# One-hot marks of the plain sum passes: one VectorE comparison in place of nine ScalarE activations

## The diff under test

In both sum passes the marks are made by VectorE: one comparison for equality of all lanes with the eight places of each slot, 128x1024 float32, both operands read from SBUF with broadcasts. VectorE makes the marks of three batches first, and then, in each step, waits until the batch that last held the buffer has been summed, makes the marks of the batch three ahead, and adds the products. ScalarE has nothing to do in g1e, and in g2e only the copies of `Beforehand`.

```diff
--- before.py
+++ after.py
@@ -1910,10 +1910,9 @@
         m = Memory(nc, stack, stage)
         rows = spare[:, 0:RING * 8 * width].rearrange("p (r k n) -> p r k n", k=8, n=width)
         onehot = [m.sb(f"onehot{b}", [P, 8, P]) for b in range(MARKS)]
-        distance = m.sb("distance", [P, 8, P], F16)
         ps_u = [m.ps(f"ps_u{b}", [P, 8 * width]) for b in range(AHEAD)]
         s_rows = [[m.sem(f"rows{r}_{h}") for h in range(2)] for r in range(RING)]
-        s_onehot, s_summed, s_added, s_distance = (m.sem(x) for x in ("onehot", "summed", "added", "distance"))
+        s_onehot, s_summed, s_added = (m.sem(x) for x in ("onehot", "summed", "added"))
         early = None if beforehand is None else beforehand(m)
 
         def window_at(t, ahead):
@@ -1963,25 +1962,27 @@
 
                 batches(pe, step)
 
-            @block.scalar
-            def _(act):
-                def mark(t):
-                    wait(act, s_onehot, t)
-                    for k in range(8):
-                        act.activation(distance[:, k, :], c.lane[:, :], ACT.Abs, scale=-1.0, bias=order.place[:, t * 8 + k:t * 8 + k + 1]).then_inc(s_distance, 1)
-                    act.wait_ge(s_distance, t * 8 + 8)
-                    wait(act, s_summed, t - MARKS + 1)
-                    act.activation(onehot[t % MARKS][:, :, :], distance[:, :, :], ACT.Relu, scale=-1.0, bias=1.0).then_inc(s_onehot, 1)
-                    if window_at(t, MARKS) is not None:
-                        early.copy(act, window_at(t, MARKS))
-
-                batches(act, mark)
+            if early is not None:
+                @block.scalar
+                def _(act):
+                    def copied(t):
+                        if window_at(t, MARKS) is not None:
+                            early.copy(act, window_at(t, MARKS))
+
+                    batches(act, copied)
 
             @block.vector
             def _(dve):
                 windows = Windows(nc, order, mybir.EngineType.DVE, -8, U)
 
+                def mark(t):
+                    if t < NBT:
+                        wait(dve, s_summed, t - MARKS + 1)
+                        dve.tensor_tensor(onehot[t % MARKS][:, :, :], bc(c.lane[:, :].rearrange("p (k e) -> p k e", k=1), [P, 8, P]),
+                                          bc(order.place[:, t * 8:t * 8 + 8].rearrange("p (k e) -> p k e", e=1), [P, 8, P]), ALU.is_equal).then_inc(s_onehot, 1)
+
                 def step(t):
+                    mark(t + MARKS - 1)
                     if t == 0:
                         return
                     dve.wait_ge(s_summed, t)
@@ -1992,6 +1993,8 @@
                     if window_at(t, 2) is not None:
                         early.keep(dve, window_at(t, 2))
 
+                for t in range(MARKS - 1):
+                    mark(t)
                 batches(dve, step, NBT + 1, windows)
 
 
```

## What the kernel has to compute

```python
def gcn_conv(x, src, dst, W, b, n):       # L3
    h = x @ W
    ...
    norm = dinv[s] * dinv[d]
    msg = h[s] * norm[:, None]
    out = jax.ops.segment_sum(msg, d, num_segments=n)
    return out + b
...
x = gcn_conv(x, src, dst, W1, b1, n)      # 256 -> 128, pass g1e
x = jax.nn.relu(batch_norm(x, g1, be1))
x = gcn_conv(x, src, dst, W2, b2, n)      # 128 -> 64, pass g2e
```

## The kernel as it stood

| | us |
|---|---|
| median of 3 runs | 8,611.87 |
| lowest, highest | 8,606.48, 8,623.87 |
| span of the profiled execution | 10,477.8 |
| GpSimd busy in the profiled execution | 5,883.9 (56%) |
| TensorE busy | 6,140.8 (59%) |
| VectorE busy | 5,793.3 (55%) |
| ScalarE busy | 4,585.5 (44%) |

### Its profile

The page is one execution under the profiler, slowest core; times in us unless marked ns, Lnnn a source line. Parts: engine busy times, 40 slices in busy tenths (PEclk is TensorE's granted clock), DMA queues, the critical chain, the costliest instruction groups (busy, mean ns, idle before and its releaser), DMA issues. The chain is left out here.

```text
span 10477.8 us, 141291 instructions
## 1 busy us (share of the span) xinstructions
PE 6140.8 (59%) x34499; PEld 4258.3 (41%) x34499; DVE 5793.3 (55%) x17252; ACT 4585.5 (44%) x14176; POOL 5883.9 (56%) x6036
## 2 busy tenths in 40 slices
PE   6777566666455665565555567888874332334435
PEld 5445343344433333343333335555553222333434
DVE  8997566666555555564545567989882212211113
ACT  7986222222344444443222226777763323223332
POOL 7995455554444444425666615666655666466664
PEclk9998666666566666677666688888886555555556
DMA  2332333332222232223333325666641111111111
GB/s 60 116 115 88 99 95 95 95 95 82 64 63 63 64 77 62 63 67 102 107 105 107 107 88 165 180 176 176 176 138 45 46 46 47 40 25 23 23 24 37
DMA packets 481997, 902.98 MB, mean 86 GB/s; under 512 B 145314, under 2 KB 254780, under 8 KB 480828
## 3 DMA queue, kind: packets, MB, share of 16 engines
q0 software_dynamic: 226304, 550.69, 19.9%
q1 hardware_dynamic: 254908, 343.24, 10.4%
HBM read 820.41 MB, written 73.07 MB: 85 GB/s over the span
## 5 line engine op out<-in xcount | busy, mean ns | idle before, releaser
L1310 POOL DMA_INDIRECT all_Y<-table,all_row x3328 | 3209.9, 965 | 2895.1 <-DVE all_Y L1594 1551.9
L1941 POOL DMA_INDIRECT all_Y<-table,all_row x1664 | 1570.0, 943 | 841.0 <-issue 484.7
L1365 PE MATMUL be_ps_u<-all_Y,be_onehot 128*128 128x258 f32 x1664 | 657.2, 532 | 535.5 <-DVE all_acc L1606 309.5
L1957 PE MATMUL g1e_ps_u<-all_Y,g1e_onehot 128*128 128x128 f32 x1664 | 368.3, 353 | 833.6 <-issue 741.4
L1365 PE MATMUL a1e_ps_u<-all_Y,a1e_onehot 128*128 128x264 f32 x1664 | 781.3, 604 | 25.4 <-DVE all_acc L1606 24.1
L1991 DVE TENSOR_TENSOR all_acc<-all_acc,g1e_ps_u 128x128 f32 x832 | 238.5, 287 | 985.6 <-DMA all_window<-kept_window_dst 750.1
L1606 DVE TENSOR_TENSOR all_acc<-all_acc,be_ps_u 128x258 f32 x832 | 349.5, 420 | 614.8 <-remote 428.6
L1365 PEld LDWEIGHTS be_ps_u<-all_Y,be_onehot 128*128 128x128 f32 x1664 | 373.1, 255 | 769.8 <-issue 662.7
L1957 PEld LDWEIGHTS g1e_ps_u<-all_Y,g1e_onehot 128*128 128x128 f32 x1664 | 318.8, 262 | 883.0 <-issue 798.8
L1365 PE MATMUL te_ps_u<-all_Y,te_onehot 128*128 128x264 f32 x1664 | 605.6, 475 | 98.7 <-DVE all_Y L1586 63.1
L1365 PE MATMUL a2e_ps_u<-all_Y,a2e_onehot 128*128 128x66 f32 x1664 | 371.9, 359 | 483.4 <-DVE all_acc L1606 396.8
(11 more groups left out here) (573 smaller groups left out, 16726.9 us busy)
## 6 DMA issues: line engine op xcount, KB each, us to landing
all_Y<-table,all_row POOLq DMA_INDIRECT x4992
a1e_place_row<-places_dst SPq DMA_DIRECT2D x52, 512.0 KB
a2e_place_row<-places_dst SPq DMA_DIRECT2D x52, 512.0 KB
be_place_row<-places_src SPq DMA_DIRECT2D x52, 512.0 KB
te_place_row<-places_src SPq DMA_DIRECT2D x104, 256.0 KB
all_Y<-lows_dst SPq DMA_DIRECT2D x98, 256.0 KB
all_Y<-codes_dst SPq DMA_DIRECT2D x98, 256.0 KB
all_acc<-lows_src SPq DMA_DIRECT2D x49, 512.0 KB
```

The source lines that it names most:

```text
L1310: pool.indirect_dma_start(out=rows[:, r, k, :], out_offset=None, in_=table, in_offset=bass.IndirectOffsetOnAxis(ap=order.row[:, t * 8 + k: ...
L1365: pe.matmul(ps_u[k % 4][:, 0:R], onehot[b][:, k, :], rows[:, t % RING, k, WEIGHT0:value_c0 + HC] if dot else summand[:, b, k, :], start=Tr ...
L1941: pool.indirect_dma_start(out=rows[:, r, k, :], out_offset=None, in_=table, in_offset=bass.IndirectOffsetOnAxis(ap=order.row[:, t * 8 + k: ...
L1957: last = pe.matmul(ps_u[u][:, k * width:(k + 1) * width], onehot[b][:, k, :], rows[:, r, k, :], start=True, stop=True)
```

## Measured

The kernel now needs 1.5% more time.

The changed kernel takes 8,739.58 us in the median (8,737.47 to 8,742.30), where the kernel before takes 8,614.37 us, each over four runs: a ratio of 1.0147, 95% interval 1.0135 to 1.0159, or about 125 us more. The loss is clear of the noise, and under 2%.

A forecast was written before the change was run, and what follows sets the result against it. GpSimd's gathers were taken to set the pace of both sum passes. A delay of 0.55 us per batch over 208 batches made 115 us, taken as 100 us on top of 8,612: 8,712 us, range 8,605 to 8,840.

The forecast's parts named there:

- GpSimd sets the pace; unloading ScalarE shortens nothing: Two sum passes: gathers cost GpSimd about 10.0 us per batch; taking 3.5 us off ScalarE shortens nothing.
- The comparison costs VectorE about 1.2 us, which is off the path: Sum passes: the added 128x1024 comparison takes 1.2 us; VectorE has 4.5 us per batch, far under 10.0.
- One gather per batch is held: Sum passes: a 1.2 us comparison nearly always meets one gather of a 1.25 us cadence, delaying it 0 to 1.2 us.
- the 0.37 us by which it was put late: Last attention pass: a gather due at 6972.59 during VectorE's two-SBUF-operand product ended at 6973.89, 0.37 us late.
- The size: on average half of a 1.2 us comparison, put at 0.55 us per batch, 115 us: Sum passes: gather delay averages half the comparison, about 0.55 us per batch; 208 batches make 115 us.
- The discount to 100 us: Sum passes: some delay may hide behind TensorE's long idle time put down to "issue", so 100 us is taken.
- The rival that the delay falls where GpSimd waits for TensorE: Sum passes: delay falls where GpSimd waits for TensorE to free the ring of rows; stays 8,612 us (same: 0.26).

## Afterwards

### Why the prediction was right, and where its size was off

The main cause: VectorE's new comparison reads two operands from SBUF, and once per batch a gather of GpSimd, the engine that sets the pace of both passes, waits until that comparison ends. The mean gather grew from 944 ns in the kernel before (second profile, span 8,624.2 us) to 1,019 ns, 125 us over 1,664 gathers, and the kernel became 125 us slower: 8,739.58 us. With one operand of the same comparison moved to PSUM, no gather waited and the kernel was back at 8,617 us, against 8,619 us before.

- **GpSimd sets the pace; unloading ScalarE shortens nothing.** Right. In the second profile of the kernel before, eight gathers of 0.944 us with gaps of 0.30 us make 10.0 us per batch and a pass of 1,038.6 us, with no other wait between its first gather and its last. Nine activations fewer per batch on ScalarE gave nothing back.
- **The comparison costs VectorE about 1.2 us, which is off the path.** Right: it measures 1.225 us. With 3.29 us of additions VectorE has 4.5 us of work in the 10.0 us of a batch. By engine time alone the change would have been free.
- **One gather per batch is held.** Right: 102 of 832 gathers in each pass take over 1 us. Adding the comparison to the first pass of the kernel before, where nobody reads its result, cost 70 us; so neither the order of the marks nor ScalarE is the reason. The evidence, one gather of the attention pass beside a VectorE product, was read too broadly: the 0.37 us by which it was put late are 0.35 by its row, 0.23 us of a late start (a gap of 0.54 us in place of 0.30) and only 0.12 us of a longer run. In the two sum passes held gathers start after the usual gap of 0.30 us and lose all their time while they run. Why that one started late is not shown; its end, 0.82 us after the product, is like theirs.
- **The size: on average half of a 1.2 us comparison, put at 0.55 us per batch, 115 us.** Close, in part by luck. A gather is held from an early point of its run until VectorE's instruction ends, so the loss depends on where in the cadence of 1.247 us the comparison starts, and that is set by when TensorE has finished a batch: nearly all of VectorE's idle time before the comparison, 627.6 of 642.8 us in the first pass, ends there. The long gathers lost 0.71 us in the pass with rows of 128 values and 0.52 us in the one with rows of 64, a mean of 0.6, which is half of 1.2. But each pass has one phase of its own, and two phases need not average to one half. Putting the comparison behind the additions changed them: long gathers of 1.22 us in place of 1.65 in the first pass, and of 1.75 in place of 1.46 in the second.
- **The discount to 100 us, as TensorE's idle time might hide part of the delay.** Wrong. The idle time is there in both profiles of the kernel before, first in the one whose span was 10,477.8 us, over a fifth more than the kernel takes, then in the second:

```profile
L1957 PE MATMUL g1e_ps_u<-all_Y,g1e_onehot 128*128 128x128 f32 x1664 | 368.3, 353 | 833.6 <-issue 741.4
```
```profile
L1957 PE MATMUL g1e_ps_u<-all_Y,g1e_onehot 128*128 128x128 f32 x1664 | 428.7, 439 | 618.3 <-DMA all_Y<-table,all_row 452.9
```

  The second profile names what ends most of it, 452.9 of 618.3 us: the gathered rows. TensorE waits for GpSimd, so a later gather only moves TensorE back. The rival that the delay falls where GpSimd waits for TensorE failed for the same reason. The long profile has 80.2 us of such waits, all in the second pass; the second profile has none in either pass, and the whole of the delay was paid.

The Trainium skill, page "SBUF — State Buffer", section "Who interferes with whom", states that a VectorE instruction with two SBUF inputs contends with a GpSimd instruction that reads SBUF, and that one with at most one SBUF input, outside its two-port modes, does not. The traces agree on both: 1.65 us for the held gather with two SBUF inputs, 0.94 us with one of them in PSUM. The gather's row numbers lie in SBUF; that their reading is what waits was not tested. The same section of the Trainium skill says that a probe saw DMAs stalled by a copy but not by `tensor_tensor`. Here a `tensor_tensor` does hold back an indirect DMA issued by GpSimd, by 0.71 us in the first pass, and the measurement decides.

### What to carry to other kernels

Where GpSimd issues gathers back to back, moving work to an idle VectorE isn't always free: look at where its operands lie, and keep one of them in PSUM, or leave the work on ScalarE. Here even the form with one operand in PSUM gained nothing on the kernel before (8,617 against 8,619 us), as ScalarE was never what the pass waited for. To see it in a profile, don't look at busy shares but at the single instruction of the pacing engine: one gather of 1.65 us among seven of 0.94 is the whole loss of the first pass. And compare a profile's span with the kernel's time before its waits are used in a sum.

### What the runs showed of the hardware that was not expected

Each gather that a single comparison held ended 0.80 to 0.83 us after it, whether the gather had started 0.08 or 0.89 us into it, and in the attention pass one ended 0.82 us after a product of 0.68 us; undisturbed, a gather takes 0.94 us. So it seems to wait at one point, about 0.94 - 0.81 = 0.13 us after its start. A gather that had started 0.44 us ahead of the comparison was past that point and ran at its usual length.

Where both start nearly together, which one waits turns over within 0.05 us. In the second pass of the kernel with the comparison behind the additions, seven gathers started between 0.16 us ahead of the comparison and 0.03 us after its start; all took 0.94 to 0.95 us. The next later start, by 0.08 us, was held for the whole comparison. One of the seven, and then that one:

```profile
8569.72 1.28 DVE L1981 TENSOR_TENSOR g2e_onehot<-all_lane,all_place 128x1024 f32<-128x1024 f32 x1 [0.17 <-issue]
8569.75 0.94 POOL L1940 DMA_INDIRECT all_Y<-table,all_row  x1 [0.30 <-issue]
```
```profile
7623.50 1.22 DVE L1981 TENSOR_TENSOR g2e_onehot<-all_lane,all_place 128x1024 f32<-128x1024 f32 x1
...
7623.58 1.96 POOL L1940 DMA_INDIRECT all_Y<-table,all_row  x1 [0.30 <-issue]
```

The comparison took 1.25 us twice and 1.28 us once among those seven, and every other single comparison, in all four kernels that make it, took 1.22 to 1.23 us, with its second operand in SBUF or in PSUM. So there VectorE seems to have waited a little for the gather. With a waiting point 0.13 us after its start, a gather that starts 0.03 us into a comparison would reach it while the comparison runs; the comparison then does not hold from its recorded start on. Where in the comparison the hold begins is open.
